# Adding a causal mask on VectorE instead of TensorE in an adaLN transformer block

**Profile.** One profiled execution on the slowest core, in us unless ns is written; L12 is line 12 of the kernel. 1 busy time (PEld: TensorE's weight loads), 2 busy tenths in 40 slices (PEclk: granted clock), 3 DMA queues, 4 the chain that ended last, 5 costly groups with the idle time before them and its releaser, 6 DMA issues.

```text
span 2828.1 us, 33974 instructions
## 1 busy us (share of the span) xinstructions
PE 2731.5 (97%) x13064; PEld 2247.3 (79%) x13064; DVE 1283.8 (45%) x2108; ACT 1109.9 (39%) x2029; POOL 1038.7 (37%) x691
## 2 busy tenths in 40 slices
PE   3999999999999999999799999999999999999999
PEld 1787888877888888888588888888888888888887
DVE  4454445457767666676543233333333332332321
ACT  2232333346656666665343233232333222333222
POOL 2343434468777777776430111101111011111110
PEclk7999999999999999999899999999999999999999
DMA  5887889642333333333220110101100011010100
GB/s 173 216 197 161 169 165 196 156 144 87 108 105 112 109 115 105 102 108 128 94 82 31 34 34 4 34 30 34 34 4 34 30 34 34 4 35 30 34 19 15
DMA packets 162850, 236.38 MB, mean 84 GB/s; under 512 B 39792, under 2 KB 72816, under 8 KB 162688
## 3 DMA queue, kind: packets, MB, share of 16 engines
q1 hardware_dynamic: 162688, 234.20, 31.2%
HBM read 150.14 MB, written 84.02 MB: 83 GB/s over the span
## 4 chain that ended last, share of the span: by engine, by line
PE 90%; DVE 4%; DMA 2%; POOL 1%; SPq 1%; issue 1%; ACT 1%; ACTq 0%; DVEq 0%
PE banks L283 29%; PE banks L285 28%; PE banks L284 28%; PE banks L668 4%; DVE neg_max L1120 1%; DMA ln_stats<-mean_rstd 1%; POOL probs L1352 1%; DVE pT_lo L1137 1%; PE banks L651 1%; PE banks L587 0%; DMA qk_rows<-qk_stage 0%; DVE oT_lo L1147 0%; SPq L328 0%; DMA x1T<-x_res 0%; SPq L472 0%
## 5 line engine op out<-in xcount | busy, mean ns | idle before, releaser
L1224 DVE TENSOR_TENSOR aT_lo<-relu,aT_hi 128x512 fp32r<-128x512 f32 x256 | 189.6, 740 | 900.0 <-ACT aT_hi L960 899.9
L959 ACT ACTIVATE relu<-banks,b_columns 128x512 f32<-128x512 f32 x256 | 176.6, 690 | 782.1 <-PE banks L285 782.1
L1352 POOL TENSOR_SCALAR probs<-probs,inv_sum 128x512 f32<-128x512 f32 (+6 forms) x256 | 425.8, 1675 | 103.3 <-DVE inv_sum L1127 102.7
L283 PE MATMUL banks<-h2T_hi,w_hi 128*128 128x512 f32 x1024 | 399.3, 390 | 12.1 <-DVE h2T_lo L1218 12.1
L285 PE MATMUL banks<-h2T_hi,w_lo 128*128 128x512 f32 x1024 | 399.4, 390 | 0.0
L284 PE MATMUL banks<-h2T_lo,w_hi 128*128 128x512 f32 x1024 | 399.3, 390 | 0.0
L285 PE MATMUL banks<-aT_hi,w_lo 128*128 128x512 f32 x1024 | 398.5, 389 | 0.0
L283 PE MATMUL banks<-aT_hi,w_hi 128*128 128x512 f32 x1024 | 398.3, 389 | 0.0
L284 PE MATMUL banks<-aT_lo,w_hi 128*128 128x512 f32 x1024 | 398.3, 389 | 0.0
L882 ACT ACTIVATE pT_hi<-banks 128x512 fp32r<-128x512 f32 (+3 forms) x384 | 188.1, 490 | 232.6 <-PE banks L668 232.2
L1137 DVE TENSOR_TENSOR pT_lo<-banks,pT_hi 128x512 fp32r<-128x512 f32 (+3 forms) x384 | 212.4, 553 | 110.0 <-ACT pT_hi L882 109.5
(11 more groups left out here) (132 smaller groups left out, 5162.1 us busy)
## 6 DMA issues: line engine op xcount, KB each, us to landing
qk_rows<-qk_stage SPq DMA_DIRECT2D x128, 256.0 KB, 4.4
xn<-in_x SPq DMA_DIRECT2D x16, 1024.0 KB, 6.4
xt<-in_xT SPq DMA_DIRECT2D x16, 1024.0 KB, 8.4
v_rows<-v_stage SPq DMA_DIRECT2D x64, 256.0 KB, 4.3
x_res<-in_xT SPq DMA_DIRECT2D x64, 256.0 KB, 3.3
x1T<-x_res SPq DMA_DIRECT2D x64, 256.0 KB, 2.0
x_group<-x1T SPq DMA_DIRECT2D x16, 1024.0 KB, 5.0
out<-x_group SPq DMA_DIRECT2D x16, 1024.0 KB, 4.2
```

The costliest lines, as they stand in the source:

```text
L283: pe.matmul(out, a_hi, b_hi, start=start, stop=False)
L959: act.activation(relu[:, i % 2, :], a_ps[i % 2], ACT.Relu, bias=b1_cols[:, i:i + 1])
L1224: dve.tensor_tensor(aT_lo[:, i % 2, :], relu[:, i % 2, :], aT_hi[:, i % 2, :].bitcast(F32), ALU.subtract).then_inc(a_lo_done, 1)
L1352: pool.tensor_scalar(p, p, inv_sum[:, g % 2, i:i + 1], None, ALU.mult).then_inc(norm_done, 1)
```

**Starting point.**

- median of three runs: 2826.88 us (2826.66 to 2827.22)
- the profiled execution's own time: 2829.89 us
- its span in the trace: 2828.1 us
- mean granted clock of TensorE, as a share of the full one: 0.991
- busy PE / PEld / DVE / ACT / POOL, of the span: 97% / 79% / 45% / 39% / 37%
- busy from 1000 to 1100 us (attention), same order: 97.5 / 81.6 / 69.6 / 62.1 / 74.5 us of 100
- shares of the chain that ended last: PE 90%, DVE 4%, DMA 2%, POOL 1%, ACT 1%

**Computes.**

```python
h = layernorm(x) * (1 + ca) + sa
q, k, v = h @ wq, h @ wk, h @ wv            # per head; q and k rotated, both scaled
s = einsum('bhik,bhjk->bhij', q, k)
mask = (i < j)
s = s - 1e30 * mask
p = softmax(s)
x = x + ga * ((p @ v) @ wo)
h = layernorm(x) * (1 + cb) + sb
x = x + gb * (relu(h @ W1 + b1) @ W2 + b2)
```

**Modification.** The matmul of a bfloat16 identity with a bfloat16 mask, the last one into each diagonal block, is left out, with the two bfloat16 tables and the semaphore for them. VectorE adds the float32 mask to the diagonal block in PSUM and then, after a wait for that add, takes the maximum.

```diff
                 for c in range(0, (i + 1) * P, 512):
                     end = min((i + 1) * P, c + 512)
-                    diagonal = end == (i + 1) * P
                     ins = three(pe, s_ps[n % 2][:, c:end], q[par][:, 0, rows_], q[par][:, 1, rows_],
-                                k[par][:, 0, c:end], k[par][:, 1, c:end], True, not diagonal)
-                    if diagonal:
-                        ins = pe.matmul(s_ps[n % 2][:, i * P:end], ident16[:], mask16[:], start=False, stop=True)
+                                k[par][:, 0, c:end], k[par][:, 1, c:end], True, True)
                 ins.then_inc(scores_done, 1)
...
             def maxima(g, i):
                 n = g * NT + i
                 dve.wait_ge(scores_done, n + 1)
+                corner = s_ps[n % 2][:, i * P:(i + 1) * P]
+                dve.tensor_tensor(corner, corner, mask[:], ALU.add).then_inc(masked, 1)
+                dve.wait_ge(masked, n + 1)
                 dve.tensor_reduce(neg_max[:, g % 2, i:i + 1], s_ps[n % 2][:, 0:(i + 1) * P], AX.X, ALU.max,
                                   negate=True).then_inc(max_done, 1)
...
-            dve.wait_ge(ident_in, 16)
             dve.wait_ge(mask_in, 16)
-            dve.wait_ge(mean_made, 1)
-            dve.tensor_copy(ident16[:], ident[:])
-            dve.tensor_copy(mask16[:], mask[:]).then_inc(masks_made, 1)
```

More of the change, by code:

```diff
@@ L128, in build @@
         ident = kept("ident", [P, P])
-        ident16 = kept("ident16", [P, P], BF16)
-        mask16 = kept("mask16", [P, P], BF16)
         mod = kept("mod_columns", [P, 7, KB, B])
@@ L234, in build @@
         gate_steps = sem("gate_steps")
-        masks_made = sem("bf16_tables_made")
         weights_hi, weights_lo, weights_lo_pool = sem("weights_hi"), sem("weights_lo"), sem("weights_lo_pool")
@@ L255, in build @@
         wo_in, wo_hi_made, wo_lo_made = sem("wo_loaded"), sem("wo_hi_made"), sem("wo_lo_made")
-        scores_done, max_done, exp_done = sem("scores_done"), sem("max_done"), sem("exp_done")
+        scores_done, masked, max_done, exp_done = sem("scores_done"), sem("scores_masked"), sem("max_done"), sem("exp_done")
         inv_done, norm_done, last_norm_done = sem("inv_done"), sem("probs_normalised"), sem("last_probs_normalised")
@@ L641, in scores @@
                 if n == 0:
-                    pe.wait_ge(masks_made, 1)
                     pe.wait_ge(mod_done, 3)
```

**Outcome.** The edit hardly moved the run time (-0.17%).

The change takes the kernel from 2827.65 us (17 runs, 2825.38 to 2831.78) to 2822.94 us (17 runs, 2821.22 to 2825.98). The ratio is 0.9983, with a 95% interval of 0.9976 to 0.9991: faster, by 4.7 us. The forecast was 12 us. The profiled execution took 2821.22 us, at a mean granted clock of 0.991 as before.

What follows compares the result with a forecast made beforehand. TensorE was taken to bound attention, busy 97.5 us of 100. A gain of 0.43 us a head made 14 us over 32 heads, cut to 12 us for slots without an output unit: 2815 us, range 2803 to 2828 us.

Steps and rivals of the forecast that it cites:

- A mask matmul: In attention on TensorE: each of 256 mask matmuls costs 0.13 us, 1.04 us a head, 33 us in all.
- An add with its wait: On VectorE: each of 256 adds, with the wait for its own result, takes an estimated 0.35 us; nearest operation 0.288 us.
- the adds vanish in VectorE's idle time: In attention: most add time falls where VectorE waits for ScalarE; only the 1024-column maximum lengthens TensorE's 0.63 us wait, by 0.35 us.
- Two masks of a head: The two masks TensorE saves soon behind its wait for the 1024-column maximum are lost, leaving six savings of 0.13 us.
- late normalising ahead of the next transposes: The late 1024-column maximum holds up the reciprocal and GpSimd's normalising, needed by the next transposes, so two masks are lost.
- 6 x 0.13 - 0.35 = 0.43 us: Gain of each head in attention: six masks saved at 0.13 us, less one add of 0.35 us.
- So a head gains ... 0.43 us, and 32 heads 14 us: Over attention: the gain of 0.43 us a head was taken for all 32 heads, 14 us.
- slots without an output unit: Some such slots, shorter on TensorE, give back a little more, bringing the gain from 14 to 12 us.
- The way to slower: Later maxima add three more 0.35 us waits a head; a head loses 0.36 us, kernel 2838 us; slower had chance 0.12.

**Why the prediction was right in its direction and wrong in its size.**

The kernel became faster, 2827.65 to 2822.94 us, inside the forecast range of 2803 to 2828 us, but by 4.7 us and not by the 12 that were forecast.

The main cause of what was measured: the change moves work off TensorE in all eight row blocks of a head, but VectorE's add at the widest block, and in the first head of a batch also the one at the narrowest, stands in a chain through VectorE that TensorE already waited for: in an ordinary head that wait grew from 0.63 to 1.08 us. Taking the mask matmuls away with no add in their place made the kernel 17.9 us faster; the adds put on top of the matmuls made it 12.9 us slower. The two together are the small gain. With the widest block's mask alone put back on TensorE the kernel took 2817.03 us, and with the narrowest put back too 2814.01 us, though TensorE then does more work than after the change.

The time of a head is read from the trace, from the maximum over its widest scores (1024 columns, one in each head) to the next head's: 31 steps for 32 heads. An ordinary head is one that is neither in the first batch nor the first of its own. Point by point:

- A mask matmul was put at 0.13 us of TensorE, from the starts of its neighbours. That held: 0.12 us in the trace after.
- An add with its wait was put at 0.35 us, from a subtraction of the same shape. That held: 0.33 us from its start to that of the maximum.
- That the adds vanish in VectorE's idle time except behind the widest scores held for the ordinary head: all eight adds, with the matmuls kept, made it 0.30 us longer, not eight times that.
- Two masks of a head were taken to be lost in the wait behind the widest scores. It is nearer to three: with no add in their place the removal gains 0.64 us in an ordinary head, five masks' worth. The two of the prediction were lost, but the reason given for them, late normalising ahead of the next transposes, is not what the rows show. The narrowest block's mask falls into the wait itself. The mask of the block with 256 columns falls into a short wait for another low part from VectorE: the matmul behind it starts 0.47 us after the start of that low part, with and without the mask. The third is the widest block's own mask.
- So the gain of an ordinary head was mis-sized, at 6 x 0.13 - 0.35 = 0.43 us. From the start of the last matmul of the widest scores to the end of the wait it is 2.90 us before and 2.82 us with the masks left out, since VectorE's maximum then starts 0.42 us after that matmul's start and not 0.50: 0.08 us is all that is kept of two masks. After the change the same stretch is 3.16 us. An ordinary head keeps the other five masks, about 0.60 us, and pays 0.26 us, which makes 0.34; it gained 0.32 us on average.
- The step that failed is the next one: "So a head gains ... 0.43 us, and 32 heads 14 us", less 2 us for slots without an output unit. One ordinary head was multiplied by 32, but eleven of the 31 steps from head to head are of another kind. Measured step by step, the twenty ordinary ones (two of them in the last batch, where the step has another length) gained 6.4 us; the six later first heads of a batch lost 0.3 us, because of a second wait, behind the narrowest block (with that block's mask put back on TensorE as well, such a step fell from 24.88 to 24.64 us); the first four steps lost 1.45 us; the last lost 0.2 us. Together -4.4 us. Of the 8.9 us that are missing from 31 x 0.43 = 13.3, the first four steps make 3.2, the first heads of a batch 2.9, the ordinary heads 2.2 and the last step 0.6. So the unlike steps cost 6.7 us, where the prediction set 2 us aside.
- The first four steps are those of the first batch, whose heads have no output units at all, and the step into the second. With the masks left out and no add they took 85.13 us, against 85.34 before: the removal was worth next to nothing there, and from 605 to 667 us TensorE waited 2.9 us for GpSimd's normalising, against 0.6 before. With the adds on top of the matmuls they took 87.40 us. These figures are of one trace each.
- The way to slower, three more waits of 0.35 us in each head, did not come about: TensorE's waits for VectorE from 700 to 1280 us were 29 before and 30 after, and only grew, from 14.4 to 27.3 us in all. In the first batch, from 605 to 667 us, they grew from 3.3 to 4.9 us (7 before, 8 after).

What stays open: why the first four steps did not come back to their old time with the widest and the narrowest block's masks on TensorE (86.31 us, 85.34 before). With the widest alone there they took 85.97 us, less although one more add is left, so single traces do not settle it. The adds of the six other blocks are the suspects; no run took them apart.

**What to carry to other kernels.**

Work moved from the busiest engine to a half idle one is not priced by the idle share, but by its place: look in each period for the few waits in which the busy engine already stands still for the other, and see whether the new work comes ahead of one of them. What is saved just before such a wait is lost too, so count only what is saved between the end of one wait and the start of the chain to the next. Where a schedule has unlike periods (the first batch, the first head of a batch), price each kind by its own rows before multiplying; and consider moving the work only where it does not stand in the chain, as in the run that left two of eight blocks where they were and gained 13 us in place of 5.

**What the runs showed of the hardware.**

A bfloat16 matmul of 128 columns among float32 ones cost TensorE 0.12 us from start to start at the full granted clock. In the timeline of the kernel before, its weight load starts only with the mask matmul itself. Behind the widest scores that is 0.23 us after the start of the matmul ahead (1207.24):

```profile
1207.47 0.10 PEld L651 LDWEIGHTS banks<-mask,ident 128*128 128x128 bf16 x1 [0.27 <-issue]
```

The loads of the float32 matmuls around it mostly start with the matmul ahead of them. For the idle time before the mask's load the profile often names "issue", time in which the engine waited for nothing that it shows. The cause was not tested.

On VectorE two distances of the timeline after differ: from a 128x128 subtraction to the next operation, which does not need its result, it is 0.20 us from start to start (1157.36 to 1157.56), and from an add of that shape to the maximum that waits for it 0.33 us (1155.67 to 1156.00). The Trainium skill, page "VectorE: DVE Perf Modes", section "The DRAIN you can't avoid", says that in a chain of copies a semaphore after each one cost nothing extra. The two distances here are 0.13 us apart, but between other operations and with a wait in one of them; no run took that wait away, so what it costs is not shown.
